# Cross-attention and a 16-expert feed-forward on one core: residual of batch 0 added in PSUM, batch 1 scaled on VectorE, choice and expert work reordered

### What is the reference?

```python
q = layernorm(x) @ Wq.T + bq;  k = ctx @ Wk.T + bk;  v = ctx @ Wv.T + bv      # 16 heads of 8
x = x + (softmax(q k^T / sqrt(8)) v) @ Wo.T + bo
y = layernorm(x)
xn = y * rsqrt(mean(y*y) + 1e-5) * norm_scale
vals, idx = top_k(xn @ wg + bg, 4);  gates = softmax(vals)                     # 16 experts
h = xn @ w1[e] + b1[e];  a = min(h[::2], 7);  b = clip(h[1::2], -7, 7)
s = a * sigmoid(1.702 a) * (b + 1)
x = x + y + sum over e of gate[e] * (s @ w2[e] + b2[e])
```

### Which lines change?

Batch 1 is scaled by `normalise(2)` on VectorE between the value blocks and the first maximum; `normalise_1`, the two POOL instructions for it and their tiles go. The value matmuls L1067 move ahead of the projections, `project(2)` right behind `scores(0)`, `queries(2)` ahead of `shift(0)`. The order of shifts, exponentials, denominators and values of batch 0 is 0, 1, 3, 2, and `scores(1)` comes ahead of shifts 1 to 3. `residual` of batch 0 goes: PE adds x with an identity matmul (`add_x`) into the bank in which `combine` then accumulates; moments and scaling read PSUM, and ACT copies the sum to x1 (`keep_x1`). `logits` is cut into high and low matmuls, for batch 0 ahead of all of expert 0. POOL does splits 0 to 3 and `add_bias(1)`, then waits for the gates of batch 0. The clamp of expert 0 moves to ACT. For batch 1, te is made by POOL, as e to the power td, in place of ACT's exponential and its two table loads. `renormalise_1` is cut in two around step 5. The gates are spread and transposed behind the odd half of expert 2. Warm-up matmuls drop from 30 to 25.

```diff
-ON_SCALAR = (2, 3, 4, 6, 7, 10, 11)
+ON_SCALAR = (0, 2, 3, 4, 6, 7, 10, 11)
+SHIFTS = (0, 1, 3, 2, 4, 5, 6, 7)
@@ POOL
+            nc.gpsimd.memset(euler[:], 2.718281828459045).then_inc(euler_set, 1)
...
                 if b:
-                    pool.wait_ge(shifted_psum, n - G + 1)
+                    pool.wait_ge(shifted_psum, SHIFTS.index(g) + 1)
...
+            def choice_1():
+
+                pool.wait_ge(euler_set, 1)
+                pool.wait_ge(td_made, B)
+                nc.gpsimd.tensor_tensor(te[:, 1], euler[:], td[:, 1], ALU.pow).then_inc(te1_made, 1)
...
             power(2)
-            pool.wait_ge(rstd_made, len(NORM_STEPS))
-            nc.gpsimd.tensor_tensor(mrs[:], mv[:, 1, :, 0], rstd[:, 1], ALU.mult).then_inc(mrs_made, 1)
-            pool.wait_ge(mrs_made, 1)
-            nc.gpsimd.tensor_scalar(nmrs[:], mrs[:], -1.0, None, ALU.mult).then_inc(nmrs_made, 1)
...
             add_bias(0)
-            add_bias(1)
...
             power_12(0)
-            power_12(1)
-            split(0)
...
-            for e in range(1, 7):
+            power_12(1)
+            for e in range(4):
+                split(e)
+            add_bias(1)
+            pool.wait_ge(gate_made, 1)
+            for e in range(4, 7):
                 split(e)
             power_1(0)
-            for e in range(7, 13):
+            for e in range(7, 12):
                 split(e)
...
-            for e in range(13, E):
+            for e in range(12, E):
                 split(e)
             power_1(1)
+            choice_1()
@@ VectorE
+            def x1_of(i, t):
+                b = NORM_STEPS[i][0]
+                return x1[:, 1, t] if b else WO[0][i][:, t * P:(t + 1) * P]
...
             def moments_2(i):
                 b, lo, hi = NORM_STEPS[i]
-                dve.wait_ge(x1_made, i + 1)
+                if b:
+                    dve.wait_ge(x1_made, 1)
+                else:
+                    dve.wait_ge(wo_psum, i + 1)
...
-                if hi == T:
-                    nc.vector.tensor_scalar(v2a[:, b], mv2[:, b, :, 1], EPS, None, ALU.add).then_inc(v2a_made, 1)
+
+            def base_variances(b):
+                nc.vector.tensor_scalar(v2a[:, b], mv2[:, b, :, 1], EPS, None, ALU.add).then_inc(v2a_made, 1)
...
                 dve.wait_ge(r12_made, i + 1)
+                dve.wait_ge(x1_kept, i + 1)
...
             value_blocks()
+            normalise(2)
...
             for i in range(2):
-                residual(i)
                 moments_2(i)
                 variances_2(i)
             renormalise(0)
+            base_variances(0)
...
             dve.wait_ge(b1p_made, 1)
-            upper(0)
             weigh(0)
@@ ACT
+            def keep_x1(i):
+                _, lo, hi = NORM_STEPS[i]
+                act.wait_ge(stats2_made, hi)
+                nc.scalar.copy(x1[:, 0, lo:hi], WO[0][i][:, lo * P:hi * P].rearrange("p (t c) -> p t c", c=D)
+                               ).then_inc(x1_kept, 1)
...
             query(1)
-            normalise_1()
             project_out(2)
-            exponential(0)
             query(2)
-            for n in range(1, G):
+            for n in SHIFTS[0:G]:
                 exponential(n)
-            for e in range(8):
+            for e in range(4):
                 high_half(e)
-            for n in range(G, 2 * G):
-                exponential(n)
-                high_half(2 * n)
-                high_half(2 * n + 1)
+            exponential(4)
+            high_half(4)
+            high_half(5)
+            exponential(5)
+            high_half(6)
+            exponential(6)
+            keep_x1(0)
+            exponential(7)
+            keep_x1(1)
+            for e in range(7, 10):
+                high_half(e)
             high_part(0)
+            high_half(10)
             high_part(1)
-            choice(0)
-            nc.scalar.preload_act_table(ACT.Gelu_apprx_sigmoid)
+            for e in range(11, E):
+                high_half(e)
...
-            step(0)
-            step(1)
+            upper(0)
+            choice(0)
+            nc.scalar.preload_act_table(ACT.Gelu_apprx_sigmoid)
+            activate(0)
             gates(0)
+            activate(1)
             for n in range(2, 5):
                 step(n)
-            renormalise_1()
+            renormalise_1(0, 2)
             step(5)
+            renormalise_1(2, T)
...
             step(8)
-            nc.scalar.preload_act_table(ACT.Exp)
-            choice(1)
-            nc.scalar.preload_act_table(ACT.Gelu_apprx_sigmoid)
@@ PE
+            def add_x(i):
+
+                _, lo, hi = NORM_STEPS[i]
+                if i == 0:
+                    pe.wait_ge(xb_made, 1)
+                    pe.wait_ge(pr_made, G)
+                else:
+                    pe.wait_ge(den_made, 1)
+                nc.tensor.matmul(WO[0][i][:, lo * P:hi * P], ident, x_sb[:, 0, lo:hi].rearrange("p t c -> p (t c)"),
+                                 start=True, stop=False, skip_group_check=True)
...
             scores(0)
+            project(2)
             pe.wait_ge(kbd_made, B)
-            warm_up(4, 6)
-            project(2)
-            warm_up(1, 6)
+            warm_up(3, 6)
+            queries(2)
             shift(0)
-            queries(2)
-            shift(1)
             scores(1)
-            shift(2)
-            shift(3)
-            for g in range(G):
+            for n in SHIFTS[1:G]:
+                shift(n)
+            for g in SHIFTS[0:G]:
                 denominator(0, g)
-            for g in range(G):
+            for g in SHIFTS[0:G]:
                 values(0, g)
+            add_x(0)
+            add_x(1)
             shift(4)
             shift(5)
             combine(0)
...
             pe.wait_ge(pr_made, G)
-            warm_up(7, 5)
+            warm_up(4, 5)
             transpose_xn(0)
+            pe.wait_ge(x1_kept, 1)
+            warm_up(2, 4)
             pe.wait_ge(oT_made, 2)
-            warm_up(2, 3)
             transpose_xn(1)
-            pe.wait_ge(x1_made, 2)
-            warm_up(3, 2)
-            odd_half(0)
-            logits(0)
-            logits(1)
-            even_half(0)
+            warm_up(2, 4)
+            logits_high(0)
+            logits_high(1)
+            logits_low(0)
+            logits_low(1)
+            up(0)
             up(1)
...
-            up(2)
+            odd_half(2)
             spread_gates(0)
             transpose_gates(0)
+            even_half(2)
+            up(3)
             spread_gates(1)
             spread_gates(2)
-            up(3)
```

More of the change, by code:

```diff
@@ L658, in _ @@
             step(2)
-            residual(2)
+            residual_1()
             step(3)
@@ L662, in _ @@
             variances_2(2)
+            base_variances(1)
             step(4)
@@ L714, in query @@
                 nc.scalar.activation(qT[:, b, cols], qw[:, cols], ACT.Identity, bias=par("bq")).then_inc(q_made, 1)
-            def normalise_1():
-                act.wait_ge(nmrs_made, 1)
-                for t in range(T):
-                    nc.scalar.activation(xl[:, 1, t], x_sb[:, 1, t], ACT.Identity, bias=nmrs[:, t:t + 1],
-                                         scale=rstd[:, 1, t:t + 1]).then_inc(xl1_made, 1)
+            def keep_x1(i):
[3 more added lines that the diff above has]
+                               ).then_inc(x1_kept, 1)
             def exponential(n):
                 b, g = divmod(n, G)
-                act.wait_ge(shifted_psum, n + 1)
+                act.wait_ge(shifted_psum, SHIFTS.index(n) + 1)
                 nc.scalar.activation(pr[:, b, g], SC[b][g][:], ACT.Exp, scale=SCALE).then_inc(pr_made, 1)
@@ L729, in bases @@
                 act.wait_ge(nmr_made, 2 * (b + 1))
+                if b == 0:
+                    act.wait_ge(x1_kept, 2)
                 for t in range(T):
@@ L732, in bases, with renormalise_1 @@
                                          scale=r1p[:, b, t:t + 1]).then_inc(base_made, 1)
-            def renormalise_1():
+            def renormalise_1(lo, hi):
                 act.wait_ge(nmr12_made, 1)
                 act.wait_ge(xlT_psum, 3)
-                for t in range(T):
+                for t in range(lo, hi):
                     nc.scalar.activation(xn[:, 1, t], x1[:, 1, t], ACT.Identity, bias=nmr12[:, t:t + 1],
@@ L926, in combine @@
                     last = nc.tensor.matmul(WO[b][i % 2][:, t * P:(t + 1) * P], oT[:, b, t * P:(t + 1) * P],
-                                            par("woT"), start=True, stop=True)
+                                            par("woT"), start=b == 1, stop=True, skip_group_check=b == 0)
                 last.then_inc(wo_psum, 1)
@@ L950, in transpose_base, with logits_high, logits_low @@
                 last.then_inc(baseT_psum, 1)
-            def logits(i):
+            def logits_high(i):
                 b, lo, hi = NORM_STEPS[i]
                 pe.wait_ge(xh_made, i + 1)
-                pe.wait_ge(xlo_made, i + 1)
```

(26 more changed lines are left out.)

50 lines of the change are left out of this document (23 added, 27 removed).

### What did one profiled run look like?

How to read it: one execution, slowest core, us unless ns; L and a number is a source line. 1 busy time by engine, 2 the same in 40 slices (tenths; PEclk the granted TensorE clock), 3 DMA queues, 4 the chain that set the end, 5 groups by cost and what they waited for, 6 DMA issues and landing times.

```text
span 116.6 us, 1512 instructions
## 1 busy us (share of the span) xinstructions
PE 106.9 (92%) x436; PEld 64.6 (55%) x436; DVE 91.4 (78%) x215; ACT 58.5 (50%) x107; POOL 35.5 (30%) x55
## 2 busy tenths in 40 slices
PE   5888789789997999979999999999999999999990
PEld 2363332526646485647756674656766766667540
DVE  0684849983899979626997998888998778878871
ACT  4147559881356716499679942441933323322400
POOL 1362999589996003992000000000400000000000
PEclk9999999999999999999999999999999999999999
DMA  3779950000000377533300003998436430000002
GB/s 85 257 223 336 341 188 0 6 3 0 0 3 11 110 289 273 226 95 76 90 20 0 3 11 126 235 274 254 106 113 203 131 92 0 0 0 0 0 0 90
DMA packets 8551, 12.44 MB, mean 107 GB/s; under 512 B 1072, under 2 KB 3904, under 8 KB 8544
## 3 DMA queue, kind: packets, MB, share of 16 engines
q1 hardware_dynamic: 8256, 12.05, 33.4%
q10 hardware_dynamic: 288, 0.32, 0.8%
HBM read 11.77 MB, written 0.59 MB: 106 GB/s over the span
## 4 chain that ended last, share of the span: by engine, by line
PE 63%; DVE 16%; issue 6%; ACT 5%; POOL 4%; DMA 3%; DVEq 0%; ACTq 0%; POOLq 0%
PE bank L1051 19%; PE bank L1011 10%; PE bank L1012 9%; PE bank L1015 9%; DMA x_sb<-in_x 3%; POOL r L355 3%; PE bank L887 2%; PE bank L1003 2%; PE bank L878 2%; ACT ge L773 2%; PE bank L991 1%; PE bank L908 1%; PE bank L926 1%; PE bank L899 1%; DVE bt L581 1%
## 5 line engine op out<-in xcount | busy, mean ns | idle before, releaser
L1011 PE MATMUL bank<-xh,w1h 128*128 128x512 f32 x64 | 35.2, 550 | 0.9 <-ACT ge L773 0.9
L773 ACT ACTIVATE ge<-bank,b_sb 128x512 f32<-128x512 f32 x32 | 21.5, 683 | 27.6 <-PE bank L1015 27.6
L1051 PE MATMUL bank<-sg,w_sb 128*128 128x512 f32 x62 | 31.4, 593 | 0.0
L1012 PE MATMUL bank<-xh,w1l 128*128 128x512 f32 x64 | 25.4, 397 | 0.0
L1015 PE MATMUL bank<-xlo,w1h 128*128 128x512 f32 x64 | 25.3, 395 | 0.0
L608 DVE SCALAR_TENSOR_TENSOR sg<-ge,pg 128x512 f32<-128x512 f32 x31 | 21.6, 697 | 2.0 <-ACT ge L773 1.8
L581 DVE TENSOR_SCALAR bt<-bank,b1p 128x512 f32<-128x512 f32 x25 | 18.7, 747 | 5.6 <-PE bank L1015 5.6
L1011 PEld LDWEIGHTS bank<-xh,w1h 128*128 128x128 f32 x64 | 12.1, 188 | 10.6 <-issue 3.5
L1012 PEld LDWEIGHTS bank<-xh,w1l 128*128 128x128 f32 x64 | 12.1, 189 | 6.6 <-issue 5.3
L598 DVE SCALAR_TENSOR_TENSOR pg<-bt,gates 128x512 f32<-128x512 f32 x23 | 15.7, 682 | 0.0
L1051 PEld LDWEIGHTS bank<-sg,w_sb 128*128 128x128 f32 x62 | 11.6, 188 | 4.3 <-issue 1.7
(11 more groups left out here) (110 smaller groups left out, 125.5 us busy)
## 6 DMA issues: line engine op xcount, KB each, us to landing
gates<-gate_rows SPq DMA_DIRECT2D x29, 256.0 KB, 3.7
w_sb<-in_w SPq DMA_DIRECT2D x4, 512.0 KB, 5.7
w_sb<-in_w SPq DMA_DIRECT2D x4, 256.0 KB, 6.0
x_sb<-in_x SPq DMA_DIRECT2D x2, 256.0 KB, 3.4
out<-o_sb SPq DMA_DIRECT2D x1, 256.0 KB, 3.5
out<-o_sb SPq DMA_DIRECT2D x2, 128.0 KB, 1.8
cx<-in_ctx ACTq DMA_DIRECT2D x1, 160.0 KB, 3.3
pk<-in_first ACTq DMA_DIRECT2D x1, 148.5 KB, 4.0
```

The lines of the kernel that those rows point to most:

```text
L773: nc.scalar.activation(ge[n % NS][:], HA[n % 2][:], ACT.Gelu_apprx_sigmoid, bias=b1_sb[:, n % E:n % E + 1]).then_inc(ge_made, 1)
L1011: nc.tensor.matmul(dst[:], high, xh[:, b], start=True, stop=False)
L1012: nc.tensor.matmul(dst[:], low, xh[:, b], start=False, stop=False)
L1051: nc.tensor.matmul(ACC[b][:], w2_sb[:, e], sg[n % NS][:], start=False, stop=last, skip_group_check=True).then_inc(down_done, 1)
```

### How fast was the old version?

| | |
|---|---|
| median of 3 runs | 118.75 us (118.66 to 118.92) |
| the profiled execution | 118.4 us, its span 116.6 us |
| busy in the span | PE 106.9, VectorE (DVE) 91.4, ACT 58.5, POOL 35.5 us |
| TensorE clock granted | 1.00 |

### What was predicted before the run?

The prediction took PE to bound the kernel; front 1.4, choice 1.2 and steps 4 to 13 0.9 sum to 3.5 us, so 118.4 becomes 114.9 profiled, and 115.2 with 0.35 added for the runs' median; range 113.9 to 117.0.

### Faster or slower?

Change in run time: -3.5%.

The changed kernel takes 114.56 us (median of 4 runs, 114.3 to 114.92) against 118.7 us of the kernel before beside it. The ratio is 0.9653, with a 95% interval of 0.9621 to 0.9685: faster by 3.5%, 4.1 us. Run again in a later group it took 114.56 us once more, ratio 0.9646 (0.9633 to 0.9659). Its profiled execution took 114.3 us with a span of 112.5 us; before it was 118.4 and 116.6. The forecast was 115.2, with a range of 113.9 to 117.0.

What follows compares the result with a forecast made beforehand.

Steps and rivals of the forecast that it cites:

- The bound: PE, busy throughout 61.3 to 110.0 us before; only an earlier start or closed holes before it could win.
- The front: Everything up to batch 0's last high part, predicted to end near 25.9 instead of 27.31: 1.4 us gained.
- signs of being wrong: PE idle over 0.5 us in steps 4 to 13, exponentials 4 to 7 not sooner, or any 4.5 us step.
- ACT's chain: In the front, ACT's exponentials, casts, x1 copies and high parts from shift 4 (19.1) to the last high part: 6.6 us.
- The residual in PSUM: Batch 0's front: two identity matmuls in PE's idle time replace two VectorE additions, one on the path, 0.4 us.
- The choice: From last high part to combine 2's end: gates ready 1.3 us before PE asks, gT's wait covered, 1.2 us gained.
- Steps 4 to 13: From combine 2 to the dense part: PE's 0.9 us idle, nearly all for gelu, credited as gained.
- POOL's power of 16 columns: Ahead of batch 1's weighing: 2.9 us, bounds 1.04 and 5.9, free against some 4.4 us available.
- ACT did keep the front: Rival: ACT's copies and casts hold the last high part at 26.8 or later, giving 116.4 us; 14%.
- POOL's power does not lock VectorE: Rival on batch 1's choice: POOL's power is slow (116.7 us) or locks VectorE's passes (117.0 us); 9%.
- The clock did not fall: Rival: with fewer warm-ups PE's clock falls, 2.27 us more per step at the lower level, 119.7 with two; 7%.

Runs made afterwards that it cites:

- a12: The changed kernel with POOL's second power ahead of its two small bias instructions and ACT's cast 10 behind the last high part: 114.43 us, ratio 0.9638.
- a10: The changed kernel with batch 1's scaling as before, two POOL instructions and four ACT passes ahead of ACT's copy: 115.18 us, ratio 0.9690.
- a3: The changed kernel with batch 0's residual added on VectorE as before, without identity matmuls or x1 copies: median 117.23 us, 12 runs from 115.82 to 118.71.
- a9: a3 with 16 instead of 8 warm-up matmuls in PE's holes around the transposes: 116.06 us, ratio 0.9773.
- a6: The changed kernel with expert 0's odd half between the high and low logits of batch 0: 114.52 us, ratio 0.9640.
- a4: The changed kernel without POOL's wait for the gates, so splits run beside batch 0's choice: 114.48 us, ratio 0.9644.
- a5: a4 with, in addition, the clamp of expert 0 on VectorE ahead of the weighing: 115.03 us, ratio 0.9677.
- a1: The changed kernel with all four ACT scalings of batch 1 ahead of step 5 again, not split: 115.22 us, ratio 0.9713.
- a2: The changed kernel with batch 1's exponential on ACT again, between two table loads: 115.25 us, ratio 0.9707.
- a7: The changed kernel without its 13 warm-up matmuls behind the first projections: 116.63 us, ratio 0.9806.

### Why the prediction held, and where it did not

**The bound.** That PE's dense part would stay as it was and only its start would move: so it is, 2.27 us for a step on both sides.

**The front, 1.4 predicted, 1.40 measured, by luck: two errors cancel.** Scores of batch 1 at 13.6 (13.74 measured) were right. The denominators' transpose was not: 17.3 predicted, 18.14 measured. VectorE's maxima do end near the 17.3 that I had (14.94 + 2.51 = 17.45), but the transpose waits for PE, and I had no term for the denominators that PE makes behind the last exponential. Each is an fp32 matmul in two passes, eight in all, seven of them in the row of 16.10. The last exponential ends at 15.36 + 1.58 = 16.94, the two passes that want it start at 17.08 and 17.51, and the second ends at 17.51 + 0.59 = 18.10. The row of before had shown this wait (0.18 for PE ahead of 18.82). Shift 4 thus started at 19.66 where I had it ready near 18.9, and exponential 4 at 20.29. That is one of the signs of being wrong that I had named, and it came: exponentials 4 and 5 (20.29, 21.38) are not sooner than before (20.11, 21.20), only 6 and 7 are (22.23, 22.97 against 22.91, 24.00). So the transpose gained 0.7, and the other 0.7 came between it and the last high part, 8.49 us before and 7.77 after, where I had 8.6. The second error is in ACT's chain: 6.6 us predicted, 25.91 - 20.29 = 5.6 measured, as this part of the chain of waits of the changed kernel shows (start, length, what):

```profile
20.29 0.60 ACT pr L742
...
20.89 0.60 ACT w1h L773 x2
...
21.48 0.50 ACT pr L742
...
22.82 0.27 ACT x L736
```

I added durations of instructions that overlap their neighbours. In the chain, where each counts only until the next starts, it is 0.50 to 0.60 for an exponential, 0.30 for a cast and 0.27 for a copy of x1, where I had 0.60, 0.34 and 0.42. Nor was ACT alone the limit: from 22.82 + 0.27 on the chain leaves it for VectorE and PE. VectorE's second scaling waits 0.3 us for POOL's power at 24.28, and the last high part starts at the end of its transposes. Moving the power and the cast (a12) does little alone. Undone one at a time in the changed kernel, the scaling on VectorE (a10, 0.6) and the PSUM residual (a3 and a9, 1.1 to 1.3) cost 1.7 to 1.9 us, more than the front gained; so neither number is the share that the part brought.

**The residual in PSUM** I credited with a VectorE addition and with nothing for the change of source. The first addition is on the path as I said, at 0.4; the source was worth 0.7 us more beside the splits (a3: 1.43 against 0.73). Its price, which I named but put into idle time, is on the chain: the identity matmuls at 18.89 hold shift 4 until 19.66, and a3, without them, has it 0.8 us sooner after its input.

**The choice, 1.2 predicted, 1.40 measured.** lgb at 26.9 (26.97), the gates at 31.0 (31.13), PE's asking at 32.3 (32.35), so a lead of 1.3 (1.22), and no wait for gT. og took the 0.4 that I had; td took 0.36 and not 0.2, because POOL's addition of bias 1 ran until 26.96 + 1.30 = 28.26 beside it, 0.5 longer than I had (in a6, where td comes at 28.82, behind that addition, it takes 0.18). Combine 2 at 39.7 (39.47; the sum of the jobs had given 39.1). That the halt and the clamp hide in the lead is shown by a4 and a5. So neither paid by itself. What the traces show is PE's idle time, 0.87 us before and 0.01 after, most of it the wait for gT, which the even half of expert 2 and expert 3 now cover. Of the other 0.5, some 0.4 is that PE makes the high logits from 25.47 on, ahead of the mark at 25.91. What the logits ahead of expert 0 are worth stays open; I did not undo that order by itself.

**Steps 4 to 13, 0.9 predicted, 1.31 measured: this term was mis-sized.** I took it from the idle time of the window, length less busy. Matmul durations overlap, 0.40 us long and 0.23 apart, so a part of each hole vanishes in the busy sum. The trace of before has the two holes:

```profile
50.39 0.50 PE L1011 MATMUL bank<-xh,w1h 128*128 128x512 f32 x1 [0.64 <-ACT ge L773]
...
61.29 0.50 PE L1011 MATMUL bank<-xh,w1h 128*128 128x512 f32 x1 [0.25 <-ACT ge L773]
```

The matmuls ahead of them start at 49.35 and 60.64. From start to start, less the usual 0.23, the holes are 0.81 and 0.42, so 1.23 where the idle times give 0.9. Measured by undoing the two parts they are 0.66 (a1) and 0.69 us (a2). That POOL's power of 16 columns takes 2.9 us on the line of the two quick rows was right (2.93), and it ends 1.2 us ahead of the weighing.

**The sum** was 3.5 and the profile shows 4.1, and the missing 0.6 is 0.4 in the steps and 0.2 in the choice.

**The rivals.** ACT did keep the front from being still shorter, but not to 26.8. POOL's power does not lock VectorE: the pass at 56.21 takes 0.68 in the middle of it. So the exclusive lock of the Trainium skill (SBUF — State Buffer, Who interferes with whom), by which it would have waited, is not seen for the power, while beside splits VectorE's instructions do lengthen (a cast from 0.17 to 0.77 in a4). The clock did not fall (granted 1.00 all through), yet the mechanism is real: a7 shows it, 1.4 to 2.8 us above for 13 matmuls less. With the 12 warm-ups at the front's start and 13 behind, the change left enough of them; the 7% were for a thing that lies near, and a3, with 8 of its warm-ups around the transposes, meets it in 10 of 12 runs.

### What carries over to other kernels?

Where one engine is dense and its work fixed, find the last thing that holds its start, and every hole ahead of the dense part; price holes by the distance between starts, not by idle time from a busy sum. Give the slow side chain a lead of at least its own uncertainty, and know its size: inside it, halts and moved instructions are worth nothing; beyond it they cost in full. When a change removes work in front of PE, look at whether PE is still busy enough to keep its clock.

### What did the runs show of the hardware that I had not expected?

* A VectorE scaling of two 128x128 tiles beside POOL's splits takes 1.43 us from SBUF and 0.73 us from PSUM; from SBUF without splits beside it it takes 0.60.
* POOL's power costs 0.72, 1.04 and 2.93 us for 2, 4 and 16 columns: 0.16 us a column and 0.4 on top, though one of 4 columns took 1.48. A VectorE pass beside it keeps its 0.68 us.
* In a7 PE was busy for 2.15 us between 22 and 26 us, with no wait over 1.3 us, and its granted clock stood at 0.50 from then until 32 us, although work had come back. The 2.1 us lost are more than any part of this change that was undone is worth.
* A kernel whose runs scatter by 3 us can be one whose clock falls in some of them: a3's times follow its granted clock (1.00, 0.985, 0.971), and with 8 more warm-up matmuls it keeps 0.996 or more.
